# Down product in float16 halves, residual sum in PSUM, a buffer for tanh of its own, choosing divided, and all instruction lists set anew

### Which function is being tuned?

```python
x = x + attn(layernorm(x))   # 16 heads of 64, causal; attn(h) = LN(h + heads @ Wo) * gamma + beta
x = x + ffn(layernorm(x))    # 32 experts, top 8 of a softmax, weights renormed

def body(acc, ws):           # one expert, over all tokens
    guw, dw, w_e = ws
    g, u = jnp.split(x @ guw.T, 2, axis=-1)
    y = u * jax.nn.silu(g) @ dw.T
    return (acc + y * w_e[:, None], None)
```

### Which lines change?

- The down weights are split into float16 halves once at the start, and each unit's `a32` is split by an ACT copy (`unit_high`) and a POOL subtraction (`unit_low`), 256 of each. The down product is then three float16 matmuls.
- The layer norm after attention writes its output into PSUM bank `XB` instead of `y0`; gamma and the residual sum are applied there.
- `th`, the output of tanh, has its own buffer; tanh of unit 0 no longer waits for the store of the expert weights.
- The choice of the top 8 experts is divided in two (`choose`, `mark_chosen`).
- The splitting of the weights is cut into 11 parts, with the value weights scaled later; the query and key weights alone come first.
- Each engine's list is written anew: its own list for batches 0 and 1, a loop for n = 2 to 13, and its own list for 14 and 15. In the last list the gate and up products and the value products take turns over more PSUM banks. Increments of a semaphore `waits_met` between waits (`apart`) are gone.

```diff
             def down_product(m, j):
-                mm(bank[XB][:, :], wd32[:, j, :], a32[:, j % RING, :], j == 0, j == EP - 1).then_inc(down_mm, 1)
+                pe.wait_ge(a_lo_done, m * EP + j + 1)
+                product(bank[XB][:, :], wh(WD, j * D, D), wl(WD, j * D, D), a_hi[:, j % 2, :], a_lo[:, j % 2, :],
+                        j == 0, j == EP - 1).then_inc(down_mm, 1)
...
+            def unit_high(p, j):
+                act.wait_ge(a32_done, p * EP + j + 1)
+                wait(act, down_mm, p * EP + j - 1)
+                copy(a_hi[:, j % 2, :], a32[:, j % RING, :]).then_inc(a_hi_done, 1)
...
+            def unit_low(p, j):
+                pool.wait_ge(a_hi_done, p * EP + j + 1)
+                pool.tensor_tensor(a_lo[:, j % 2, :], a32[:, j % RING, :], a_hi[:, j % 2, :], ALU.subtract).then_inc(a_lo_done, 1)
...
+            def residual_apply(m):
+                wait(act, out_ready, m)
+                norm_apply(m, 1, y0, by_chunk(XB))
...
             def add_input(p):
-                dve.tensor_tensor(y0[:, :, :], y0[:, :, :], gam[:, :, :].to_broadcast([P, C, D]), ALU.mult).then_inc(yg_done, 1)
+                dve.tensor_tensor(by_chunk(XB), by_chunk(XB), gam[:, :, :].to_broadcast([P, C, D]), ALU.mult).then_inc(yg_done, 1)
...
-                dve.tensor_tensor(x1[:, :, :], y0[:, :, :], xb[:, :, :], ALU.add).then_inc(x1_done, 1)
+                dve.tensor_tensor(x1[:, :, :], by_chunk(XB), xb[:, :, :], ALU.add).then_inc(x1_done, 1)
...
             def gate_tanh(p, j, b):
                 act.wait_ge(g_mm, p * EP + j + 1)
-                if j == 0:
-                    act.wait_ge(comb_stored, 16 * (p + 1))
-                else:
-                    act.wait_ge(gth_done, p * EP + j)
+                wait(act, gth_done, p * EP + j)
...
+            gate_product(15, 0, G); up_product(15, 1, U); gate_product(15, 1, S0); turn_weights(15); gate_product(15, 2, R1)
+            up_product(15, 2, S1); gate_product(15, 3, G); up_product(15, 3, U); gate_product(15, 4, S0)
```

More of the change, by code:

```diff
@@ L20 @@
 MAX_UNIT = 2.0 ** 13
-MAX_UNIT_PAIR = float(np.full(2, MAX_UNIT, np.float16).view(np.float32)[0])
+UNIT_SHIFT = 2.0 ** -8
 NEG = -3.0e38
@@ L52, in prob_col, with layer @@
     return {0: c * P, 1: 512 + (c - 1) * P, 2: 1024 + (c - 2) * P, 3: 896}[t]
-def layer(nc, x, wq, wk, wv, wo, gamma, beta, gate, gate_up, down, ident_c, mask_c, future_c, out):
+def layer(nc, x, wq, wk, wv, wo, gamma, beta, gate, gate_up, down, ident_c, mask_c, future_c, units_c, out):
     with ExitStack() as ctx:
@@ L146, in score_bank, with by_chunk @@
         def score_bank(h, u):
[L147 to L155, removed]
+            return (S0, S1)[(h + u) % 2]
+        def by_chunk(k):
+            return bank[k][:, :].rearrange("p (c d) -> p c d", c=C)
         def half(k):
             return bank[k][:, :].bitcast(F16)
-        waits_met = sem("waits_met")
         ident_loaded, consts_loaded, wd_loaded = sem("ident_loaded"), sem("consts_loaded"), sem("wd_loaded")
@@ L205, in wait @@
         def wait(eng, s, value):
[L207 removed]
+            if value > 0:
                 eng.wait_ge(s, value)
[L210 to L216, removed]
         block = ctx.enter_context(nc.Block())
@@ L232, in _ @@
             sp.dma_start(unsplit(WG), gate).then_inc(w_loaded[WG], 16)
[L233 to L296, removed]
-                        if j == 0:
[L298 to L339, removed]
-                spread_weights(PREV, 11)
-                place_max(NEXT, 2)
-                spread_weights(PREV, 12)
-                spread_weights(PREV, 13)
-                spread_weights(PREV, 14)
-                spread_weights(PREV, 15)
@@ L347, in _, with load_x, load_xb @@
-            sp.wait_ge(w_lo_done, WO)
-            for n in range(-AHEAD, B - OLD):
-                body(n, pieces(n))
+            for k in range(2):
+                sp.dma_start(down_part(k), down[:, 1024 * k:1024 * k + 1024]).then_inc(w_loaded[WD], 16)
+            def load_x(m):
+                wait(sp, ln_out[0], C * m)
+                sp.dma_start(xt[:, :, :], x[m:m + 1].rearrange("a (c p) d -> p (a c) d", p=P)).then_inc(x_loaded, 16)
+            def load_xb(p):
+                wait(sp, x1_done, p)
+                sp.dma_start(xb[:, :, :], x[p:p + 1].rearrange("a (c p) d -> p (a c) d", p=P)).then_inc(xb_loaded, 16)
@@ new lines, in place_qk @@
+            def place_qk(m, q):
+                if m == 0 and q == 4:
+                    sp.wait_ge(w_lo_done, 3)
+                if m == 0 and q == 6:
+                    sp.wait_ge(w_lo_done, PARTS)
+                wait(sp, score_mm, UNITS * (H * (m - 1) + 2 * q + 2))
+                sp.wait_ge(proj_lo, m * NKQ + 2 * q + 2)
+                for ab in range(2):
+                    rows, home = slice(E * ab, E * ab + E), nat[:, q % 2]
+                    sp.dma_start(score_ops[0:E, 0:2, q, ab, :], home[rows, K_HI:K_HI + 1].to_broadcast([E, 2, S])).then_inc(placed[q], 16)
+                    sp.dma_start(score_ops[0:E, 2:4, q, ab, :], home[rows, Q_HI:Q_LO + 1]).then_inc(placed[q], 16)
+                    sp.dma_start(score_ops[E:P, 0:4:2, q, ab, :], home[rows, K_LO:Q_HI + 1]).then_inc(placed[q], 16)
@@ new lines, in spread_weights, with store @@
+            def spread_weights(p, j):
+                if j == 0:
+                    sp.wait_ge(comb_stored, 16 * (p + 1))
+                wait(sp, a_lo_done, p * EP + j - RING + 1)
+                for e in range(2):
+                    sp.dma_start(a32[ED * e:ED * e + ED, j % RING, :],
+                                 comb_rows[2 * j + e:2 * j + e + 1, :].to_broadcast([ED, S])).then_inc(comb_spread[j % RING], 16)
+            def store(p):
+                sp.wait_ge(out_ready, p + 1)
+                sp.dma_start(out[p:p + 1].rearrange("a (c p) d -> p (a c) d", p=P), yT).then_inc(out_stored, 16)
@@ new lines, in turn_h, with project @@
+            def turn_h(m, b):
+                take(b, hT_lo, m + 1)
+                pe.wait_ge(ln_out[0], C * (m + 1))
+                turn32(bank[b], h32).then_inc(hT_mm, 1)
+            def project(m, k, b):
+                pair, w = k // 2, (WK, WQ)[k % 2]
+                take(b, proj_lo, m * NKQ + k + 1)
+                if k == 0:
+                    pe.wait_ge(hT_lo, m + 1)
+                    if m == 0:
+                        pe.wait_ge(w_lo_done, 2)
+                product(bank[b][:, :], wh(w, pair * P, P), wl(w, pair * P, P), hT[:, 0, :], hT[:, 1, :]).then_inc(proj_mm, 1)
@@ new lines, in values, with max_scores @@
+            def values(m, k, b):
+                side, hc = k // 4, slice(k % 4 * P, k % 4 * P + P)
+                take(b, v_lo_done, m * 8 + k + 1)
+                if k == 0:
+                    pe.wait_ge(hT_lo, m + 1)
+                    if m == 0:
+                        pe.wait_ge(w_lo_done, 3)
+                product(bank[b][:, :], hT[:, 0, hc], hT[:, 1, hc], wh(WV, side * S, S), wl(WV, side * S, S)).then_inc(v_mm, 1)
+            def max_scores(m, q, u, *two):
+                for ab in range(2):
+                    take(two[ab], max_done, m * 2 * PAIRS * MAX_UNITS + 2 * (q * MAX_UNITS + u) + ab + 1)
+                if u == 0:
+                    pe.wait_ge(proj_hi, m * NKQ + 2 * q + 2)
+                for c in MAX_CHUNKS[u]:
+                    cols, at = (c + 1) * P, max_col(c)
+                    for ab in range(2):
+                        rows = slice(E * ab, E * ab + E)
+                        done = mm(bank[two[ab]][:, at:at + cols], nat[rows, q % 2, Q_HI, c * P:c * P + P],
+                                  nat[rows, q % 2, K_HI, 0:cols], True, True)
+                done.then_inc(max_mm, 1)
@@ new lines, in turn_maxima, with scores @@
+            def turn_maxima(m, g, b):
+                take(b, rowmaxT_ready, m * QUADS + g + 1)
+                pe.wait_ge(rowmax_lo, m * QUADS + g + 1)
+                for c in range(C):
+                    last = pe.transpose(half(b)[0:8, c * P:c * P + P],
+                                        rowmax_hl[:, g, c].rearrange("p a h -> p (a h)"), ident[:, :])
+                last.then_inc(rowmaxT_mm, 1)
+            def scores(m, h, u):
+                pair, ab, b = h // 2, h % 2, score_bank(h, u)
+                take(b, exp_done, m * H * UNITS + h * UNITS + u + 1)
+                if m == 0 and h == 0 and u == 0:
+                    pe.wait_ge(masks_set, 3)
+                    pe.wait_ge(consts_set, 2)
+                    pe.wait_ge(units_loaded, 16)
+                if u == 0 and ab == 0:
+                    pe.wait_ge(placed[pair], 96 * (m + 1))
+                    if h % 4 == 0:
+                        pe.wait_ge(max_placed[h // 4], 32 * (m + 1))
+                for t in ((0,), (1, 3), (2,))[u]:
+                    cols, at = S - t * P, (384 if t == 3 else 0)
+                    dst = bank[b][:, at:at + cols]
+                    keys = slice(t * P, t * P + P)
```

(155 more changed lines are left out.)

1849 lines of the change are left out of this document (823 added, 1026 removed).

### What does the profiler show before the change?

The page is one execution under the profiler, slowest core; times in us unless marked ns, Lnnn a source line. Parts: engine busy times, 40 slices in busy tenths (PEclk is TensorE's granted clock), DMA queues, the critical chain, the costliest instruction groups (busy, mean ns, idle before and its releaser), DMA issues.

```text
span 1961.6 us, 49953 instructions
## 1 busy us (share of the span) xinstructions
PE 1795.8 (92%) x17734; PEld 1045.1 (53%) x17734; DVE 1498.7 (76%) x4449; ACT 1333.9 (68%) x2135; POOL 1145.2 (58%) x938
## 2 busy tenths in 40 slices
PE   3687999999999998999999999999999999899977
PEld 1254555555555555555555555555555555555642
DVE  6666887878777787878878787787878878787644
ACT  2576767677676767768676776867677676766742
POOL 2245656566656656665656666566656665666654
PEclk8799999999999999999999999999999999999989
DMA  5432342524434253343425344342533425243112
GB/s 162 97 72 66 89 125 67 133 65 116 99 94 118 71 130 79 105 109 94 117 63 136 78 111 109 81 117 72 131 88 99 121 73 125 72 120 93 63 44 93
DMA packets 180663, 190.96 MB, mean 97 GB/s; under 512 B 22464, under 2 KB 146240, under 8 KB 180160
## 3 DMA queue, kind: packets, MB, share of 16 engines
q1 hardware_dynamic: 180416, 187.77, 37.5%
HBM read 81.25 MB, written 5.24 MB: 44 GB/s over the span
## 4 chain that ended last, share of the span: by engine, by line
PE 82%; ACT 5%; issue 4%; DVE 2%; POOL 2%; DMA 0%; POOLq 0%; DVEq 0%; SPq 0%; ACTq 0%
PE bank_r L355 16%; PE bank_v L355 16%; PE bank_s L355 15%; PE bank_x L355 12%; PE bank_g L355 9%; PE bank_u L355 8%; PE bank_v L366 3%; ACT y L772 2%; ACT p L844 1%; ACT p_hi L764 1%; PE bank_v L450 1%; POOL rstd L1478 1%; DVE max_junk L1144 1%; PE bank_x L366 1%; ACT nat L764 1%
## 5 line engine op out<-in xcount | busy, mean ns | idle before, releaser
L1520 POOL TENSOR_TENSOR p_lo<-p,p_hi 128x1280 f16<-128x1280 f32 x256 | 670.0, 2618 | 293.3 <-ACT p_hi L764 293.1
L844 ACT ACTIVATE p<-bank_s,back 128x512 f32<-128x512 f32 (+1 forms) x768 | 457.7, 611 | 110.2 <-PE bank_s L355 107.2
L1144 DVE CUSTOM_DVE_ANT_0 max_junk<-bank_r,mask 128x256 f16<-128x256 f32 (+3 forms) x920 | 407.4, 488 | 124.5 <-PE bank_r L355 116.9
L355 PE MATMUL bank_s<-score_ops 128*128 128x512 f16 (+3 forms) x2048 | 418.2, 306 | 22.3 <-ACT p L844 21.2
L1544 POOL TENSOR_TENSOR expert_room<-expert_room 128x512 f32<-128x512 f32 x256 | 324.3, 1272 | 174.9 <-DVE expert_room L1273 129.1
L764 ACT ACTIVATE p_hi<-p 128x1280 f16<-128x1280 f32 x256 | 324.8, 1269 | 36.2 <-PE bank_v L355 33.9
L355 PE MATMUL bank_x<-expert_room,wd 128*128 128x512 f32 x512 | 271.8, 619 | 0.3 <-POOL expert_room L1544 0.3
L355 PE MATMUL bank_v<-v_hi,p_hi 128*128 128x65 f16 x2560 | 263.2, 196 | 1.8 <-DVE oT L1168 1.2
L355 PEld LDWEIGHTS bank_s<-score_ops 128*128 128x128 f16 x2048 | 163.0, 99 | 188.9 <-issue 59.2
L355 PE MATMUL bank_v<-v_lo,p_hi 128*128 128x64 f16 x2560 | 263.1, 194 | 0.0
L355 PE MATMUL bank_v<-v_hi,p_lo 128*128 128x65 f16 x2560 | 263.0, 195 | 0.0
(11 more groups left out here) (138 smaller groups left out, 3033.1 us busy)
## 6 DMA issues: line engine op xcount, KB each, us to landing
score_ops<-nat SPq DMA_DIRECT2D x768, 128.0 KB, 2.4
expert_room<-comb_rows SPq DMA_DIRECT2D x512, 128.0 KB, 2.9
xt<-in_x SPq DMA_DIRECT2D x16, 256.0 KB, 3.2
xb<-in_x SPq DMA_DIRECT2D x16, 256.0 KB, 3.5
out_y<-expert_room SPq DMA_DIRECT2D x16, 256.0 KB, 2.3
expert_room<-in_gate_up SPq DMA_DIRECT2D x1, 2048.0 KB, 10.4
score_ops<-rowmaxT SPq DMA_DIRECT2D x128, 4.0 KB
wd<-in_down SPq DMA_DIRECT2D x1, 1024.0 KB, 12.0
```

The costliest lines, as they stand in the source:

```text
L355: return pe.matmul(dst, lhsT, rhs, start=start, stop=stop, skip_group_check=shared)
L844: act.activation(p32[:, h % P_SLOTS, at:at + cols], bank[score_bank(h, u)][:, 0:cols], ACT.Exp, scale=back[:, SC_SCORE:SC_SCORE + 1]).then ...
L1144: done = dve.tensor_tensor_reduce(max_junk[:, k % 2, at:at + cols], bank[b][:, at:at + cols], mask[:, S - cols:S], 1.0, NEG, ALU.add, ALU. ...
L1520: pool.tensor_tensor(p_lo[:, slot, :], p32[:, slot, :], p_hi[:, slot, :], ALU.subtract).then_inc(p_lo_done, 1)
```

### How long did it take before?

| | before |
|---|---|
| median of 3 runs | 1963.73 us (1962.64 to 1967.05) |
| profiled execution, its own time | 1963.39 us |
| its span | 1961.6 us |
| mean granted TensorE clock | 0.971 of full speed |
| busy in the span: PE, DVE, ACT, POOL | 92%, 76%, 68%, 58% |
| busy in 1000 to 1110 us: PE, DVE, ACT, POOL | 106.65, 87.38, 76.98, 67.37 us |
| PE busy in 0-50, 50-100, 100-150, 150-200 us | 18.01, 31.39, 42.12, 35.63 us |
| PE busy in 1800-1900 and 1900-1961 us | 90.06 and 43.43 us |
| first and last of the 16 stores of the output | 319.4 and 1958.9 us |
| chain that ended last: PE | 82% |
| `p_hi` copies on ACT (128x1280, f32 to f16), 256 of them | 1269 ns each |

### What was expected?

The prediction took TensorE to bound the kernel and summed 1964 - 102 (product) + 30 (waits) - 15 (second norm) - 20 (start) - 8 (end) = 1849 us. It predicted 1848 us, range 1808 to 1885 us.

### Did it help?

New time over old: 0.9461, so faster.

The kernel went from 1963.18 to 1857.61 us (medians of 4 runs each; ratio 0.9461, 95% interval 0.9443 to 0.9479): 105.6 us less, 5.4% faster. The prediction was 1848 us.

A forecast was written before the change was run, and what follows sets the result against it.

The forecast's parts named there:

- TensorE's time is what counts: Whole kernel: TensorE is the bound, busy 106.65 of 110 us mid-run, with a pitch of about 109 us per batch.
- 0.40 us less for each of 256 down products, 102 us: Down product: one float32 product holds TensorE 1.04 us, three float16 ones 0.64 us; about 102 us less in all.
- the halves cost 30 us of new waits on TensorE: Splitting a32 on ACT and POOL: less slack and two more hand-overs before each down product, estimated at 30 us of waits.
- more PSUM banks give back 8 us at the end: Last batch: its expert units run serially on one gate bank; more banks give back about 8 us.
- the start gives back 20 us: First 200 us, TensorE idle for 73: key and query weights first and a list of its own give back 20 us.
- 15 us from the wait ahead of the second norm's transposes: TensorE's wait before the second layer norm's transposes, 49.3 us in all: the new order takes off 15 us.
- The strongest way to the other side: Down product: the longer halves chain stalls TensorE 0.9 us each time, 230 us in all, giving about 2050 us; slower: 0.03.

### Why was the prediction right, and where it was wrong?

The time fell by 106 us for two causes of different size. The larger is the new set of lists with its start and with the residual sum in PSUM: with a float32 down product put back and no halves made, the kernel took 1896.5 us, 68.0 us less than before. By the stores in the traces, about 45 of these 68 us are won ahead of the first store, which came at 274.5 us in place of 319.4; 27 us more come in the loop up to batch 11, and the end gives 5 back. The smaller cause is the float16 down product: in the new lists it takes off another 54.6 us (1896.5 to 1841.9), and making the halves gives 15.7 us back (1841.9 to 1857.6), so 39 us net. The three steps lead from one kernel to the other, so that they add up to the whole is no check of them, and they depend on their order: in the old lists the float16 product took off 43.1 us. The float32 product put back also worked on fixed tiles and was 0.03 us shorter than the real one, so up to some 8 us of the lists' share may be the product's.

**Forecast: TensorE's time is what counts.** This held. PE's busy time fell by 73.2 us and its idle time by 32.5 us, which together are the 105.7 us of the span. The pitch per batch that went with it, 109 us, was too short: in the loop it was 115.5 us before, and the 109 had taken in the two short gaps of the end.

**Forecast: 0.40 us less for each of 256 down products, 102 us.** This step failed in size, nearly by two. It took one product from the trace (1.04 us from start to start) for all of them. Over four batches the float32 product took 0.96 us in the median, from 0.86 to 1.09, and the float16 one 0.65. That would be 79 us, and the runs gave less still: with only the product exchanged the time moved by 54.6 us in the new lists and by 43.1 us in the old ones. Part of the rest went into waits: with no halves made, PE's busy time fell by 63.6 us in the new lists and its idle time rose by 9.9.

**Forecast: the halves cost 30 us of new waits on TensorE.** They cost 15.7 us, and in another place. The extra ACT copy (631 ns) and POOL subtraction (1161 ns) of each unit were free inside the loop, where POOL went from 71 to 89 us busy per batch in a pitch of 110: with and without them the store of batch 13 comes at the same time within 0.6 us. They cost in the last two batches, above all in the last, which stands alone: there a unit came every 1.5 us without them, and POOL's two operations per unit, 2.3 us, set the pace with them. From the store of batch 14 to that of batch 15 it took 64.4 us with the halves and 52.5 us without. The forecast spread POOL's 1.05 us per unit over the batch and did not ask where POOL would be the pace.

**Forecast: more PSUM banks give back 8 us at the end.** The runs show nothing of it. With the same float16 product and no halves, the old lists took 359.7 us from the store of batch 11 to the last one and the new lists 359.0; with a float32 product it was 367.3 and 372.2 us. The last gap alone is shorter in the new lists (52.5 us against 62.2 with the float16 product), but the one ahead of it is longer (88.4 against 72.0). With the halves the stretch took 374.6 us.

**Forecast: the start gives back 20 us.** This step was too small, by more than half. The first store came 44.9 us earlier with the float32 product and no halves, and 47.7 us earlier in the new kernel itself. PE's idle time in the first 200 us fell from 72.9 to 45.7 us, 27 us, and the mean granted clock there rose from 0.87 to 0.94. Up to the first store TensorE was idle for 32 us less and busy for 13 us less, for nearly the same work (2365 and 2302 matmul records). The prediction looked at idle time alone. The start was not run by itself, so this share is read from the traces, and which of its parts (the weights in pieces, the own buffer for tanh, the order) brought it is open.

**Forecast: 15 us from the wait ahead of the second norm's transposes.** The wait fell from 49.3 to 9.6 us, but waits are a poor price list. With the old lists and this wait alone taken away the kernel took 1945.4 us, 18.3 us less, since TensorE then waited for exponentials. What the prediction did not name is the place of the residual sum: put back into SBUF it costs the new kernel 26.7 us, as DVE's multiplication by gamma then takes 2.93 us in place of 0.70 behind POOL's subtraction. The loop as a whole, with no halves and a float32 product, gained 2.4 us a batch; how this divides between the order and the place of the sum was not measured.

So the net of product and halves was forecast at 72 us and was 39; the rest was forecast at 43 and was 68. The two misses nearly cancel, and that 1848 us lies within 10 us of the time is luck, not a sum of right steps.

The strongest way to the other side, a stall of TensorE of 0.9 us on each down product, did not occur: its waits for the low half sum to 8.0 us in 9 times.

### What carries over to other kernels?

Take the price of an instruction from its whole spread in the stretch that counts, not from one row; in a mixed stream the float32 down product ran from 0.86 to 1.09 us. Set the times of a fixed mark, such as the stores, side by side for both kernels: they say in which stage a gain arose, here mostly ahead of the first one. Work moved to an engine with slack is free only where that engine has slack: look at the end by itself, where one batch stands alone. When a long GpSimd instruction overlaps a VectorE instruction on the critical chain that reads two SBUF tensors, give one of the two a place in PSUM, or have the VectorE instruction come late in it.

### What did the runs show of the hardware?

A VectorE multiplication of 128x512 float32 with both inputs in SBUF, begun inside a GpSimd subtraction of 2.61 us on SBUF tensors, ended 0.55 us after it each time: it took 2.93 us when 2.38 us of the subtraction were left, 1.40 us with 0.85 left, 0.97 us with 0.42 left, and 0.69 us when it ran alone in the last batch. With one input and the output in PSUM it took 0.70 us beside the same subtraction.

After an idle stretch of 2.75 us TensorE's granted clock stood at 0.50 for the next 3.2 us and then at 1.00. In the kernel before this came behind 12 of 14 idle stretches of 2.5 to 2.8 us; behind the other two the clock stayed at 1.00.

A float32 weight load took 190 ns against 98 ns for float16, also on fixed tiles (191 ns), so it does not come from the data.
